# A language-model tower on one core: the attention maxima turned on VectorE, transfers reordered, and matmuls that nothing reads in the first stage

## The diff under test

In the first stage VectorE fills a bfloat16 tile and TensorE runs 10 matmuls of 128x128 by 128x512 on it before its first work and 32 before the first transposes; their result is overwritten. The rows of ones and zeros come by two transfers from small tiles in place of GpSimd's fills, and cover rows 48 to 63 only. In attention VectorE transposes the maxima in blocks of 32 by 32, GpSimd cuts them into three pieces as 128x32 tiles, stores these in HBM and reads them back as rows, all on its own queue and after key tile 9 in place of 12. SyncE no longer waits for loads of keys or queries to land before it goes on, and fetches the sums ahead of the loads.

```diff
# first stage
+                sp.wait_ge(fills_made, 2)
+                for dst, src in ((g.k6, row_ones), (g.q6, row_zeros)):
+                    wide = dst[MAX_ROW:UP].rearrange("r a h n -> r (a h n)").rearrange("r (x n) -> r x n", n=CW)
+                    sp.dma_start(wide, src[:].unsqueeze(1).to_broadcast([UP - MAX_ROW, wide.shape[1], CW])
+                                 ).then_inc(g.rows_set, 16)
...
+                pool.memset(row_ones[:], 1.0).then_inc(fills_made, 1)
+                pool.memset(row_zeros[:], 0.0).then_inc(fills_made, 1)
...
-                pool.wait_ge(const_made, 4)
-                pool.memset(g.k6[32:UP], 1.0).then_inc(g.rows_set, 1)
-                pool.wait_ge(g.rows_set, 1)
-                pool.memset(g.q6[32:UP], 0.0).then_inc(g.rows_set, 1)
...
+                def warm_up(n):
+                    for _ in range(n):
+                        nc.tensor.matmul(ps_qk[0][:], warm[:, 0:P], warm[:, P:P + CW], start=True, stop=True)
+                pe.wait_ge(warm_made, 1)
+                warm_up(10)
                 pe.wait_ge(pos_loaded, 16 * 4)
...
+                warm_up(32)
                 turn_x(0, 0)
...
+                nc.vector.memset(warm[:], 1.0).then_inc(warm_made, 1)
# attention
         def load_k(sp, gg):
+            sp.wait_ge(k_in, gg * 16 * LOADS)
             start_k(sp, g, gg)
-            sp.wait_ge(k_in, (gg + 1) * 16 * LOADS)
         def load_q(sp, i):
+            sp.wait_ge(q_in, i * 16 * LOADS)
             start_q(sp, g, i)
-            sp.wait_ge(q_in, (i + 1) * 16 * LOADS)
...
-                turn_max(sp, 0)
-                for i in range(STEPS):
-                    if i > 0:
-                        if i + 3 < STEPS:
-                            sp.wait_ge(scored, i * TURN)
-                            load_q(sp, i + 3)
-                        if i % QC == 0 and i // QC + 1 < NG:
-                            load_k(sp, i // QC + 1)
-                        invert_sums(sp, i - 1)
-                    if i + 1 < STEPS:
-                        turn_max(sp, i + 1)
+                for i in range(1, STEPS):
+                    invert_sums(sp, i - 1)
+                    if i + 3 < STEPS:
+                        load_q(sp, i + 3)
+                    if i % QC == 0 and i // QC + 1 < NG:
+                        load_k(sp, i // QC + 1)
...
                 def cut_max(i):
-                    pool.wait_ge(max_in, 16 * (i + 1))
+                    pool.wait_ge(max_ready, i + 1)
...
+                    pool.dma_start(g.max_parts[:], neg_parts[:]).then_inc(max_out, 16)
+                    pool.wait_ge(max_out, 16 * (i + 1))
                     for part in range(MR):
                         pool.dma_start(q6[MAX_ROW + part:MAX_ROW + part + 1, ds(i % 4, 1), :, :].rearrange("r a h n -> r (a h n)"),
-                                       neg_parts[:, part, :]).then_inc(m_in, 16)
+                                       g.max_parts[:].rearrange("(b k) r j -> r k b j", k=32)[part, 0:KT]).then_inc(m_in, 16)
...
-                        if kt == 12:
+                        if kt == LEAD + 1:
                             cut_max(i + 1)
...
-                    nc.vector.tensor_reduce(neg_max[:], part_max[:].rearrange("p h t c -> p (h t) c"), AX.X,
-                                            ALU.max, negate=True).then_inc(max_ready, 1)
+                    nc.vector.tensor_reduce(neg_max[:, 0:KT], part_max[:].rearrange("p h t c -> p (h t) c"), AX.X,
+                                            ALU.max, negate=True).then_inc(max_made, 1)
+                    dve.wait_ge(max_made, i + 2)
+                    if i > 0:
+                        dve.wait_ge(cut, 4 * i)
+                    nc.vector.transpose(neg_turned[:], neg_max[:]).then_inc(max_ready, 1)
```

More of the change, by code:

```diff
@@ L128, in embed_and_project @@
         rem = sb("qk_rem", [P, 3, CW])
+        warm = sb("warm_up", [P, P + CW], BF16)
+        row_ones, row_zeros = sb("row_ones", [UP - MAX_ROW, CW], BF16), sb("row_zeros", [UP - MAX_ROW, CW], BF16)
         ps_ta, ps_tb = ps("ps_ta", [P, CW]), ps("ps_tb", [CB, CW])
@@ L138, in embed_and_project @@
         const_made = sem("a_const_made")
+        warm_made = sem("a_warm_made")
+        fills_made = sem("a_fills_made")
         pe_pos = sem("a_pe_pos")
@@ L189, in _ @@
                     store(i)
-                hold(sp, g.rows_set, 2)
+                hold(sp, g.rows_set, 32)
                 start_k(sp, g, 0)
@@ L420, in attention @@
         part_max = sb("part_max", [P, HG, CT, S // CW])
[L421 to L424, removed]
+        neg_max, neg_turned = sb("neg_max", [P, 32]), sb("neg_max_turned", [P, 32])
+        neg_rest = sb("neg_rest", [P, 32])
+        neg_parts = sb("neg_max_parts", [P, MR, 32], BF16)
         mixed = sb("mixed", [P, CW])
@@ L439, in attention @@
         swept, reduced = sem("b_swept"), sem("b_reduced")
-        max_ready, max_out, max_in = sem("b_max_ready"), sem("b_max_out"), sem("b_max_in")
+        max_made, max_ready, max_out = sem("b_max_made"), sem("b_max_ready"), sem("b_max_out")
         cut = sem("b_cut")
@@ L466, in load_k @@
         def load_k(sp, gg):
+            sp.wait_ge(k_in, gg * 16 * LOADS)
             start_k(sp, g, gg)
-            sp.wait_ge(k_in, (gg + 1) * 16 * LOADS)
         def load_q(sp, i):
+            sp.wait_ge(q_in, i * 16 * LOADS)
             start_q(sp, g, i)
-            sp.wait_ge(q_in, (i + 1) * 16 * LOADS)
[L474 to L478, removed]
-            if i > 0:
-                sp.wait_ge(cut, 4 * i)
-            sp.dma_start(neg_rows_f[:], g.max_rows[:]).then_inc(max_in, 16)
         def invert_sums(sp, i):
@@ L500, in _ @@
             def _(sp):
-                sp.wait_ge(k_in, 16 * LOADS)
-                sp.wait_ge(q_in, 16 * LOADS)
                 load_q(sp, 1)
@@ L542, in cut_max @@
                 def cut_max(i):
-                    pool.wait_ge(max_in, 16 * (i + 1))
+                    pool.wait_ge(max_ready, i + 1)
                     if i > 0:
-                        pool.wait_ge(m_in, 16 * MR * i)
-                    pool.tensor_copy(neg_parts[:, 0, :], neg_rows_f[:]).then_inc(cut, 1)
+                        pool.wait_ge(max_out, 16 * i)
+                    pool.tensor_copy(neg_parts[:, 0, :], neg_turned[:]).then_inc(cut, 1)
                     pool.wait_ge(cut, 4 * i + 1)
-                    pool.tensor_tensor(neg_rest[:], neg_rows_f[:], neg_parts[:, 0, :], ALU.subtract).then_inc(cut, 1)
+                    pool.tensor_tensor(neg_rest[:], neg_turned[:], neg_parts[:, 0, :], ALU.subtract).then_inc(cut, 1)
                     pool.wait_ge(cut, 4 * i + 2)
@@ L554, in cut_max @@
                     pool.wait_ge(cut, 4 * i + 4)
+                    if i > 0:
+                        pool.wait_ge(m_in, 16 * MR * i)
+                    pool.dma_start(g.max_parts[:], neg_parts[:]).then_inc(max_out, 16)
+                    pool.wait_ge(max_out, 16 * (i + 1))
                     for part in range(MR):
                         pool.dma_start(q6[MAX_ROW + part:MAX_ROW + part + 1, ds(i % 4, 1), :, :].rearrange("r a h n -> r (a h n)"),
-                                       neg_parts[:, part, :]).then_inc(m_in, 16)
+                                       g.max_parts[:].rearrange("(b k) r j -> r k b j", k=32)[part, 0:KT]).then_inc(m_in, 16)
                 def normalise(i):
@@ L571, in _ @@
                     copy_v(0, kt)
-                pool.wait_ge(g.rows_set, 2)
+                pool.wait_ge(g.rows_set, 32)
                 pool.wait_ge(ones_made, 2)
@@ L688, in row_tile @@
                     if kt == 0 and i > 0:
-                        dve.wait_ge(max_ready, i)
+                        dve.wait_ge(max_made, i + 1)
                     h0, t, quarters = sweep_part(kt)
@@ L698, in whole_rows @@
                     if i > 0:
-                        dve.wait_ge(max_out, 16 * i)
-                    nc.vector.tensor_reduce(neg_max[:], part_max[:].rearrange("p h t c -> p (h t) c"), AX.X,
-                                            ALU.max, negate=True).then_inc(max_ready, 1)
+                        dve.wait_ge(max_ready, i)
+                    nc.vector.tensor_reduce(neg_max[:, 0:KT], part_max[:].rearrange("p h t c -> p (h t) c"), AX.X,
+                                            ALU.max, negate=True).then_inc(max_made, 1)
+                    dve.wait_ge(max_made, i + 2)
+                    if i > 0:
+                        dve.wait_ge(cut, 4 * i)
+                    nc.vector.transpose(neg_turned[:], neg_max[:]).then_inc(max_ready, 1)
                 def invert(i):
@@ L707, in invert @@
                     nc.vector.reciprocal(inv[:], sums[:]).then_inc(inv_ready, 1)
+                nc.vector.memset(neg_max[:], 0.0).then_inc(max_made, 1)
                 for kt in range(KT):
@@ L1681, in build @@
     g.sums = nc.dram_tensor("expert_sums", [N + P, C], F32)
-    g.max_rows = nc.dram_tensor("max_rows", [KT, P], F32)
```

(1 more changed line is left out.)

## What the kernel has to compute

```python
def reference(x, ...):                    # x: token ids (2, 2048)
    h = tok_table[x] + pos_emb            # (2, 2048, 192), pos_emb from three base-16 digits
    z = layernorm(h)
    q, k, v = split(z @ w_qkv)            # 12 heads of 16; v is not used: k takes its place
    attn = softmax(einsum('binh,bjnh->bijn', q, k) * 192 ** -0.5, axis=2)
    h = h + einsum('bijn,bjnh->binh', attn, k).reshape(2, 2048, 192) @ w_out
    return h + ffn(layernorm(h))          # 8 experts, two of them per token, and a spectral part
```

## The kernel as it stood

| what | value |
|---|---|
| time, median of 3 runs | 1830.81 us (1795.16 to 1835.89) |
| the profiled execution's own time | 1804.59 us |
| its span | 1802.8 us |
| busy in the span: PE, DVE, ACT, POOL | 1566.6, 1287.9, 1112.0, 395.8 us |
| first stage | 0 to 151 us |
| attention | 154 to 1233 us |
| granted clock, 60 to 80, 160 to 180, 260 to 280 us | 1.00, 0.50, 1.00 |
| GpSimd's fills of k_pieces and q_pieces (lines 221, 223) | 45.70 to 66.42 us |
| VectorE's four normalising operations (line 365) at the time | 45.20 to 66.82 us |

### One profiled run, no edit

How to read it: one execution, slowest core, us unless ns; L and a number is a source line. 1 busy time by engine, 2 the same in 40 slices (tenths; PEclk the granted TensorE clock), 3 DMA queues, 4 the chain that set the end, 5 groups by cost and what they waited for, 6 DMA issues and landing times. The chain is left out here.

```text
span 1802.8 us, 40136 instructions
## 1 busy us (share of the span) xinstructions
PE 1566.6 (87%) x14310; PEld 794.8 (44%) x14311; DVE 1287.9 (71%) x2120; ACT 1112.0 (62%) x2031; POOL 395.8 (22%) x629
## 2 busy tenths in 40 slices
PE   6796499988997999799979999997946989999992
PEld 2242033322332233233323333324935989999992
DVE  4667799978996899699969999932566465544552
ACT  2142088877886788688868888895237434444440
POOL 7401000110011011100110011010001555555561
PEclk9996599998999999899989999999958999999996
DMA  4064300030013000300030000001340212222224
GB/s 136 32 149 103 90 11 14 17 46 14 15 17 46 15 17 14 49 14 15 14 49 14 14 14 15 6 8 41 128 130 18 36 31 37 39 39 37 37 37 151
DMA packets 129963, 77.10 MB, mean 43 GB/s; under 512 B 72257, under 2 KB 121073, under 8 KB 129825
## 3 DMA queue, kind: packets, MB, share of 16 engines
q1 hardware_dynamic: 112354, 57.77, 14.0%
q0 software_dynamic: 17472, 17.42, 5.7%
HBM read 48.20 MB, written 26.44 MB: 41 GB/s over the span
## 5 line engine op out<-in xcount | busy, mean ns | idle before, releaser
L693 DVE TENSOR_REDUCE part_max<-ps_sweep 128x2 f32<-128x1024 f32 x768 | 901.2, 1219 | 82.6 <-PE ps_sweep L612 75.5
L679 ACT ACTIVATE probs<-ps_score 128x512 f32<-128x512 f32 x1482 | 797.0, 601 | 247.3 <-PE ps_score L600 241.5
L600 PE MATMUL ps_score<-q_pieces,k_pieces 112*32 112x512 bf16 x5928 | 459.7, 385 | 18.9 <-DMA q_pieces<-neg_max_parts 13.1
L624 PE MATMUL ps_out<-probs,v_group 128*32 128x512 f32 x3072 | 401.3, 598 | 2.8 <-ACT probs L679 1.8
L612 PE MATMUL ps_sweep<-k_pieces,q_pieces 48*128 48x512 bf16 x1536 | 284.2, 403 | 83.2 <-DVE part_max L693 66.9
L600 PEld LDWEIGHTS ps_score<-q_pieces,k_pieces 112*32 112x32 bf16 x5928 | 134.2, 95 | 352.6 <-ACT probs L679 224.3
L612 PEld LDWEIGHTS ps_sweep<-k_pieces,q_pieces 48*128 48x128 bf16 x1536 | 73.5, 93 | 336.7 <-DVE part_max L693 164.2
L1374 ACT ACTIVATE mixed_all<-ps_h 128x768 f32 (+1 forms) x71 | 57.6, 811 | 209.3 <-PE ps_h L1283 209.3
L1282 PE MATMUL ps_h<-e_x_t_a,mixed_all 128*128 128x128 f32 x852 | 167.3, 278 | 2.5 <-DVE e_x_t_b L1395 1.8
L1283 PE MATMUL ps_h<-e_x_t_b,mixed_all 65*128 65x128 f32 x852 | 166.2, 276 | 0.0
L1291 PE MATMUL ps_y<-w_all,mixed_all 128*128 x852 | 155.0, 332 | 12.0 <-issue 10.1
(11 more groups left out here) (258 smaller groups left out, 1291.2 us busy)
## 6 DMA issues: line engine op xcount, KB each, us to landing
qk_parts<-qk_parts_sb SPq DMA_DIRECT2D x24, 384.0 KB, 3.0
k_pieces<-qk_parts SPq DMA_DIRECT2D x72, 128.0 KB, 6.1
q_pieces<-qk_parts SPq DMA_DIRECT2D x288, 32.0 KB, 1.9
w_all<-in_w_dram SPq DMA_DIRECT2D x8, 576.0 KB, 8.2
expert_sums<-zero_rows SPq DMA_DIRECT2D x1, 3072.0 KB, 11.2
x_rows<-x SPq DMA_DIRECT2D x8, 384.0 KB, 2.6
w_a<-in_w_dram SPq DMA_DIRECT2D x8, 384.0 KB
f_sums<-expert_sums SPq DMA_DIRECT2D x8, 384.0 KB, 6.6
```

The lines of the kernel that those rows point to most:

```text
L600: ins = nc.tensor.matmul(banks[score_bank(u)][c:c + 32, :], k6[0:KR, (i // QC) % 2, h, kt * P + c:kt * P + c + 32], q6[0:KR, i % 4, h, :], ...
L624: ins = nc.tensor.matmul(ps_out[32 * h:32 * (h + 1), :], vcur[:, kt, h, :], probs[:, kt % 2, h, :], start=(kt == 0), stop=(kt == KT - 1))
L679: nc.scalar.activation(probs[:, kt % 2, h, :], banks[score_bank(u)], ACT.Exp, scale=SCALE).then_inc(exped, 1)
L693: nc.vector.tensor_reduce(part_max[:, h0:h0 + 2, t, c], ps_sweep[n][:], AX.X, ALU.max).then_inc(reduced, 1)
```

## Measured

Faster: a run takes 5.9% less time than it did.

| | before | changed |
|---|---|---|
| median | 1815.85 us of 4 (1795.16 to 1835.89) | 1712.30 us of 4 (1692.86 to 1731.76) |
| profiled execution, span | 1802.8 us | 1691.4 us |
| ratio | | 0.9411, 95% interval 0.9358 to 0.9464 |
| first sweep starts | 154.06 us | 116.53 us |
| from there to the first scores | 66.48 us | 53.84 us |

By this ratio the kernel is 5.9% faster. The four times of the changed kernel lie in two groups, near 1694 and near 1731 us; the ratio compares the quicker executions of both kernels, and so does the profile. The span is 111.4 us shorter: 37.5 us by the first stage, 12.6 us by the stretch up to the first scores, 60.4 us by the 24 turns, and 0.8 us by all that follows.

What follows compares the result with a forecast made beforehand. TensorE was taken as what everything else waits for in three stretches. First stage 40, first scores 12 and key loads 43, less 4 us added work, gave 91 us off 1804.6: 1714 us, range 1690 to 1757.

Steps and rivals of the forecast that it cites:

- sums first and no wait for landing: Turns loading keys: fetching the sums first, without waiting for loads to land, ends TensorE's 10.83 us stall; four loads give 43 us.
- First scores: Before the first turn's scores: GpSimd turns the maxima during the sweeps, removing the 12.66 us wait behind weight and zero transfers; 12 us.
- First stage: Chunks before the first sweep: three early chunks at 11.3 instead of 21.1 us give 29 us, the ended VectorE stall 11 us.
- The clock's term: First stage: with the clock raised, three early chunks take 11.3 instead of 21.1 us, giving 29 us.
- the float32 work then holds the clock: First stage: once 42 matmuls raise the clock, float32 chunks keep it up, as from 91 us on; part of the 29 us.
- the 42 matmuls do their work each time: Before the first chunk: 42 bfloat16 matmuls raise the clock as dense score matmuls do; the 29 us rests on it.
- Added work: In 24 turns: a VectorE transpose and one more semaphore step, perhaps 0.3 us each, 7 us if unhidden; 4 us taken.
- The strongest way to no gain: Clock does not rise (29 us back) and maxima land late, some 2 us in each of 23 turns; about 1790 us.

## Afterwards

### Why the prediction was right

The prediction was 1714 us, made as 91 us off the 1804.6 us of the profiled execution. The median is 1712.3 us. That it comes so near is luck: it averages two groups of times. The execution that answers to the one the sum started from took 1692.86 us; 111.7 us were gained there, 20.7 more than the sum.

The main cause of the gain is what SyncE's queue does in the four turns that load keys: they took 213.8 us together before and 160.7 after, 53.1 of the 111.4 us of span. The prediction said that a load of keys, issued and waited for ahead of the softmax sums, holds VectorE and behind it TensorE, four times 10.83 us, and that sums first would end this: 43 us. The mechanism was right: the four turns went from 52.6 to 54.3 us to 40.17, and putting the loads back ahead of the sums, with their waits, made them 53.2 to 53.6 again. The size was off. A stall costs more than the idle time before the sweep: the granted clock falls to 0.50 during it and is still 0.51 in the 6 us of work after it, so that a turn lost 13.3 us, 53 us in all. Another 7 us or so are the scattered longer turns of the kernel before (41.8 and 42.4 us among them), which no kernel with the maxima on GpSimd's queue shows; what made them long was not tried on its own. Of the two things that the prediction joined, "sums first and no wait for landing", the order is the larger: with the loads ahead but not waited for, 37.7 of 53.2 us remained. The sums' transfers, issued by 347.0 us, reached VectorE at 354.5, 7.5 us later, after 1.5 MB of keys issued before them; where the keys had landed first it was 1.2 us. The Trainium skill, page "DMA: Bandwidth & Descriptors", section "Queues, rings and completion order", says that on each DMA engine the descriptors of a ring are consumed in ring order; the trace agrees with that, by these 7.5 us.

First scores: 12 us predicted, 12.6 measured. The reason given was that the queue that turns the maxima has other transfers to issue first. It is two thirds of it: with the first turn's maxima turned ahead of the other transfers, by the old way through HBM, 8.4 us were gained and a wait of 4.26 was left. There the chain of transfers took 20.8 us, against 17.2 in the kernel before, and ran beside the zero rows; whether the rest needs the shorter way of the maxima is not shown.

First stage: 40 us predicted (29 by the clock, 11 by VectorE's wait for GpSimd's fills), 37.5 measured in the profile. Here the sum was near, but its two terms do not stand apart. With GpSimd's fills put back alone the first sweep began 24.8 us later, not 11: the fills hold VectorE, TensorE then stands 15.7 us, and the clock that the matmuls had raised falls to 0.50 and is at 1.00 again only from 90 us on. With the matmuls that nothing reads left out it began 25.9 us later in the profiled execution, but three other executions of that kernel were in all only 8 to 11 us above the changed kernel's best. The clock's term was itself sized a little high: of the three early chunks the third lasted 18.6 us before (76.04 to 94.59), not 21.1. The step "the float32 work then holds the clock" is borne out (pairs of 1.10 to 1.13 us and a granted clock of 1.00 from 22 to 110 us in the changed kernel), but only while TensorE had no long gap. The step says nothing of what raises it: without the 42 matmuls, unbroken float32 chunks ran at half speed from 22.2 to about 80 us in one execution.

The prediction also took it that the 42 matmuls do their work each time. That they pay as they stand is not shown: the median is 1712.30 us of four with them and 1703.42 of five without. They did it throughout only when they reached up to the first transposes: with 14 more of them all six times lie between 1691.64 and 1699.03 us, against 1692.86 to 1731.76 with 32 ahead of the transposes. In an execution with SyncE's loads put back, whose first stage is the same, the clock rose sooner, the 32 ended 2.45 us early and the granted clock was 0.50 from the first transposes to about 101 us. The two times near 1731 us have no trace; their mean granted clock, 0.93 against 0.95 in the two near 1694, would be some 80 us more at half speed (an estimate from these means), as long as that stretch. The Trainium skill, page "TensorE: Matmul & The Clock Gate", section "What's actually happening", says that half clock is the default and that activity releases it. For bfloat16 the traces agree (eight score matmuls 1.04 us, then 0.62 us); for float32 they show that unbroken work alone need not do it for 78 us (23.0 to about 101 us in that execution).

Added work: 4 us predicted. An undisturbed turn took 40.12 us before and 40.17 after, about 1 us in all; the transpose of 0.21 us hides behind TensorE. The strongest way to no gain had two parts: the clock does not rise, and the maxima land some 2 us after each turn's end. The second did not come: every turn but the last two takes 40.16 to 40.18 us from copy to copy, after the first.

### What to carry to other kernels

On a queue that works in program order, put the small transfer that an engine waits for ahead of the bulk load that is needed much later; dropping the wait for landing alone left 37.7 of 53.2 us here. Price a stall of TensorE with the slow stretch after it, by the granted clock of the windows behind it, not by the idle time alone. Matmuls that only raise the clock paid throughout here only when they lasted until the real work started, and they end sooner in an execution where the clock rises sooner: look at the idle time before the first real matmul, in more than one execution.

### What the runs showed of the hardware that was not expected

Float32 work of TensorE without a break ran at half speed for 78 us (23.0 to about 101 us, granted clock 0.50) in one execution and for 58 us (22.2 to about 80 us, by durations) in another, while dense bfloat16 work left it within some 4 us (220.54 to 224.92 us). Elsewhere float32 work was at full speed much sooner: the profiled execution of the kernel before with only the first turn's maxima moved began its chunks at 22.11 us in pairs of 2.07 and was at 1.13 by 40.41 us. In all six rises seen under float32 work the matmuls became faster in the value projection that follows a chunk's transposes (at about 37, 80, 89, 91, 91 and 101 us), in none within the 12 us of 512-column pairs. Why some passes of that stretch raised the clock and others did not, no run shows.

TensorE stood 2.45 us in one execution and the granted clock went from 1.00 to 0.50; it stood 0.78 and 1.25 us around the first transposes in another and the clock stayed up.

The profile's granted clock reads 1.00 ahead of the first change that it records, whatever the speed: pairs of 2.07 us stand at 1.00 in the first 90 us of the kernel before, and at 0.50 from 20 to 101 us of the run with SyncE's loads put back and waited for. There the duration decides.

GpSimd's fills of 13.74 and 6.92 us held four VectorE operations that take 1.25 us without them: 21.62 us in the kernel before, ending 0.40 us after the second fill. With the fills put back into the changed kernel these four ended 0.97 us after them, and TensorE waited 15.69 us.
